# Attention over heads on one core: context quarters in two pieces, reciprocals copied earlier, and blocks ended in halves on ScalarE

### What does this kernel compute?

```python
xn = _layernorm(x, axis=-1)                                   # x: (1, 2048, 128)
Q, K, V = proj(Wq, bq), proj(Wk, bk), proj(Wv, bv)            # 16 heads of 8
scores = jnp.einsum('bhqd,bhkd->bhqk', Q, K) * scale
attn = jax.nn.softmax(scores, axis=1)                         # over the heads
context = jnp.einsum('bhqk,bhkd->bhqd', attn, V)
attn_out = jnp.einsum('bsd,ed->bse', context, Wo) + bo
...
return x + attn_out + ffn(xn)                                 # sigmoid routing, top 2 of 8, shared expert
```

### What was edited?

Context of a step is written in two pieces (one quarter, then three) and not in three (one, two, one), so that the last quarter stands ahead of the sums over heads. ScalarE copies a step's reciprocal to PSUM right after the exponentials, ahead of the copy of the sums; TensorE's sums wait for that copy, and VectorE's probabilities wait for the copy of the sums. The end of a block is cut into halves of the context bank and spread over steps 4 to 8 of the next block: ScalarE copies a half out, lays the residual rows in its place, TensorE projects onto them, ScalarE copies the result out and zeroes the half. VectorE's residual addition is gone but for the last block. Two bodies instead of one stand ahead of each loop of the later blocks.

```diff
--- before.py
+++ after.py
@@ -220,6 +220,8 @@
         s_pg = sem("probs_of_gpsimd_ready")
         s_pv = sem("context_added")
         s_ctx = sem("context_copied")
+        s_seed = sem("rows_laid_under_projection")
+        s_open = sem("context_half_zeroed")
         s_proj = sem("output_projected")
         s_fin = sem("output_ready")
         s_out = sem("output_written")
@@ -345,14 +347,38 @@
             with eng.Fori(1, PAIRS) as pair:
                 body(0, pair, False)
 
             for qb in range(1, NB - 1):
                 body(qb, 0, True)
-                with eng.Fori(1, PAIRS) as pair:
+                body(qb, 1, False)
+                with eng.Fori(2, PAIRS) as pair:
                     body(qb, pair, False)
             body(NB - 1, 0, True)
-            with eng.Fori(1, PAIRS - 1) as pair:
+            body(NB - 1, 1, False)
+            with eng.Fori(2, PAIRS - 1) as pair:
                 body(NB - 1, pair, False)
             body(NB - 1, PAIRS - 1, False)
+        COPY, SEED, OUT, ZERO = (QS, QS + 2), (QS, QS + 3), (QS + 1, QS + 4), (QS + 2, QS + 4)
+        ENDING = range(QS, QS + 5)
+        def step_of_block(j, qb, pair):
+            if not isinstance(qb, int) or not isinstance(pair, int) or qb == 0:
+                return None
+            return pair * BODY + j
+        def half_bank(half):
+            return ps_c[:, 2 * P * half:2 * P * half + 2 * P]
+        def halves_to(qb, half):
+            return 2 * (qb - 1) + half + 1
 
         block = ctx.enter_context(nc.Block())
 
@@ -427,7 +453,7 @@
 
             def store(qb):
 
-                sp.wait_ge(s_fin, qb + 1)
+                sp.wait_ge(s_fin, 2 * qb + 2)
                 dst = out[bass.ds(qb * QBLK, QBLK), :].rearrange("(t p) d -> p t d", p=P)
                 sp.dma_start(dst, o_sb[:, :, :]).then_inc(s_out, 16)
 
@@ -449,7 +475,7 @@
             sp.wait_ge(s_pv, UNITS - 2 * QS)
             stage_v(KT - 1, 1)
             for half in range(2):
-                sp.wait_ge(s_fin, NB + half)
+                sp.wait_ge(s_fin, halves_to(NB, half))
                 first = (NB - 1) * QBLK + 2 * P * half
                 sp.dma_start(out[first:first + 2 * P, :].rearrange("(t p) d -> p t d", p=P),
                              o_sb[:, 2 * half:2 * half + 2, :]).then_inc(s_out, 16)
@@ -670,6 +696,8 @@
 
             def reciprocal_to_psum(u, k, count):
 
+                wait(act, s_p, u)
                 act.wait_ge(s_r, count)
                 act.copy(r_of(k), in_pair(rr, k)).then_inc(s_rc, 1)
 
@@ -682,10 +710,35 @@
 
             act.preload_act_table_set("natural_log_exp_and_others")
 
-            def context_out(uc, qb):
-                act.wait_ge(s_pv, uc + 1)
-                act.copy(ctxT[:, :], ps_c[:, :]).then_inc(s_ctx, 1)
+            def end_of_block(qb, at):
+                act.wait_ge(s_pv, qb * PER_BLOCK + at - CTX_LAG + 1)
+                if at in ZERO and at not in OUT:
+                    zero(qb, ZERO.index(at))
+                if at in COPY:
+                    half = COPY.index(at)
+                    act.copy(ctxT[:, 2 * P * half:2 * P * half + 2 * P], half_bank(half)).then_inc(s_ctx, 1)
+                if at in SEED:
+                    half = SEED.index(at)
+                    rows = x_sb[:, (qb - 1) * QS + 2 * half:(qb - 1) * QS + 2 * half + 2, :]
+                    act.wait_ge(s_ctx, halves_to(qb, half))
+                    act.wait_ge(s_base, 4)
+                    act.copy(half_bank(half), rows.rearrange("p t d -> p (t d)")).then_inc(s_seed, 1)
+                if at in OUT:
+                    half = OUT.index(at)
+                    act.wait_ge(s_proj, halves_to(qb, half))
+                    wait(act, s_out, 16 * (qb - 1))
+                    act.copy(o_sb[:, 2 * half:2 * half + 2, :].rearrange("p t d -> p (t d)"), half_bank(half)
+                             ).then_inc(s_fin, 1)
+                    if at in ZERO:
+                        zero(qb, half)
+            def zero(qb, half):
+                act.wait_ge(s_fin, halves_to(qb, half))
+                act.copy(half_bank(half).rearrange("p (t n) -> p t n", n=P),
+                         zeros[:, :].unsqueeze(1).broadcast_to([P, 2, P])).then_inc(s_open, 1)
 
             def step(u0, j, qb, pair, first):
                 u = u0 + j
@@ -710,13 +763,15 @@
                 act.wait_ge(s_sub01, u + 1)
                 act.activation(e[:, 0:1024], own_heads(par), ACT.Exp, scale=SCALE).then_inc(s_e01, 1)
                 pairs = qb * (PER_BLOCK // 2) + pair * (BODY // 2)
+                if exists(u - LAG) and not (isinstance(u, int) and u - LAG >= LAST):
+                    reciprocal_to_psum(u - LAG, j - LAG, pairs + (j - LAG) // 2 + 1)
+                if step_of_block(j, qb, pair) in ENDING:
+                    end_of_block(qb, step_of_block(j, qb, pair))
                 if j % 2 == 1 and exists(u - 3) and not exact(u - 3):
                     add_two(pairs + (j - 3) // 2 + 1)
                 if exists(u - 1):
 
                     z_to_sbuf(u - 1, j - 1, pairs + (j - 1) // 2 - 1)
-                if exists(u - LAG) and not (isinstance(u, int) and u - LAG >= LAST):
-                    reciprocal_to_psum(u - LAG, j - LAG, pairs + (j - LAG) // 2 + 1)
                 if isinstance(u, int) and u == UNITS - 2:
 
                     act.wait_ge(s_e01, UNITS - 1)
@@ -724,8 +779,6 @@
                     act.copy(last_pair_of(LAST), pair_of(rr, LAST)).then_inc(s_rc, 2)
                 if exists(u - 1):
                     rough_reciprocal(u - 1, j - 1)
-                if first and j == CTX_LAG - 1 and not (isinstance(qb, int) and qb == 0):
-                    context_out(u - CTX_LAG, qb - 1)
 
             blocks(act, step)
             act.wait_ge(s_rl, 1)
@@ -892,8 +945,9 @@
 
             def probabilities(u, k):
 
                 dve.wait_ge(s_rc, u + 1)
+                dve.wait_ge(s_zc, u + LAG)
                 r = r_of(k).unsqueeze(1).broadcast_to([P, H, P])
                 e = ex[:, k % EBUF, :].rearrange("p (h n) -> p h n", n=P)
                 dve.tensor_tensor(e, e, r, ALU.mult).then_inc(s_p, 1)
@@ -906,14 +960,6 @@
                 e = ex[:, u % EBUF, 0:P * h].rearrange("p (h n) -> p h n", n=P)
                 dve.tensor_tensor(e, e, r, ALU.mult).then_inc(s_p, 1)
 
-            def finish(qb):
-                dve.wait_ge(s_proj, qb + 1)
-                wait(dve, s_out, 16 * qb)
-                rows = x_sb[:, bass.ds(qb * QS, QS), :].rearrange("p t d -> p (t d)")
-                dve.tensor_tensor(o_sb[:, :, :].rearrange("p t d -> p (t d)"), rows, ps_c[:, :],
-                                  ALU.add).then_inc(s_fin, 1)
             def last_reciprocals(u):
 
                 dve.wait_ge(s_rr, u + 2)
@@ -926,7 +972,7 @@
 
             def finish_half(half):
 
-                dve.wait_ge(s_proj, NB + half)
+                dve.wait_ge(s_proj, halves_to(NB, half))
                 if half == 0:
                     dve.wait_ge(s_out, 16 * (NB - 1))
                 rows = x_sb[:, (NB - 1) * QS + 2 * half:(NB - 1) * QS + 2 * half + 2, :]
@@ -956,8 +1002,6 @@
                     add_mlp(DOWN_ORDER[u // 2], u // 2 + 1)
                 if by_vector(u):
                     z_of_first(u)
-                if first and j == CTX_LAG - 1 and not (isinstance(qb, int) and qb == 0):
-                    finish(qb - 1)
 
             blocks(dve, step)
             last_reciprocals(LAST_EXACT)
@@ -1165,9 +1209,8 @@
                         pe.wait_ge(s_v[(k // QS) % 2], 16 * (qb * PAIRS + pair + (-1 if k < 0 else 0) + 1))
                 if opens:
 
-                    wait(pe, s_fin, qb)
-                    if isinstance(qb, int) and qb == 0:
-                        pe.wait_ge(s_base, 4)
+                    pe.wait_ge(s_base, 4)
                     pe.matmul(ps_c[:, :], zeros[:, :], neg_ident[:, :].unsqueeze(1).broadcast_to(
                         [P, 4, P]), start=True, stop=True, skip_group_check=True)
                 s = k % QS
@@ -1186,7 +1229,10 @@
                 if isinstance(u, int) and u == BY_VECTOR:
                     pe.wait_ge(s_z, BY_VECTOR)
 
-                wait(pe, s_p, min(u - LAG + 1, LAST) if isinstance(u, int) else u - LAG + 1)
+                wait(pe, s_rc, min(u - LAG + 2, LAST) if isinstance(u, int) else u - LAG + 2)
+                if isinstance(u, int) and u - LAG + 1 >= LAST:
+                    pe.wait_ge(s_p, LAST)
                 for h in range(4):
                     ins = pe.matmul(z_of(k), ident[:, :],
                                     sum4[:, k % 2, P * h:P * h + P], start=(h == 0), stop=(h == 3))
@@ -1200,14 +1246,25 @@
                                     start=(h == 0), stop=(h == H - 1))
                 ins.then_inc(s_z, 1)
 
-            def project(qb):
-                pe.wait_ge(s_ctx, qb + 1)
-                for t in range(QS):
+            def project_half(qb, half):
+                pe.wait_ge(s_seed, halves_to(qb, half))
```

(25 more changed lines are left out.)

### What does the profiler show before the change?

One profiled execution on the slowest core, in us unless ns is written; L12 is line 12 of the kernel. 1 busy time (PEld: TensorE's weight loads), 2 busy tenths in 40 slices (PEclk: granted clock), 3 DMA queues, 4 the chain that ended last, 5 costly groups with the idle time before them and its releaser, 6 DMA issues.

```text
span 1220.4 us, 38927 instructions
## 1 busy us (share of the span) xinstructions
PE 1207.0 (99%) x15742; PEld 782.7 (64%) x15742; DVE 1185.8 (97%) x669; ACT 865.0 (71%) x1980; POOL 1132.2 (93%) x811
## 2 busy tenths in 40 slices
PE   8999999999999999999999999999999999999998
PEld 4367666666666666666666666666666666666666
DVE  8579999999999999999999999999999999999998
ACT  5456777777776777777777677777777677777774
POOL 4638999999999999999999999999999999999997
PEclk9999999999999999999999999999999999999999
DMA  2510110010011100000010110011011101000100
GB/s 81 128 62 12 38 37 29 26 37 37 27 67 39 41 24 37 37 27 28 37 70 35 39 37 28 27 37 37 27 50 54 40 27 37 37 27 28 37 28 19
DMA packets 32995, 47.73 MB, mean 39 GB/s; under 512 B 14384, under 2 KB 18608, under 8 KB 32944
## 3 DMA queue, kind: packets, MB, share of 16 engines
q1 hardware_dynamic: 32512, 46.60, 10.9%
q10 hardware_dynamic: 432, 0.40, 0.1%
HBM read 26.03 MB, written 4.19 MB: 25 GB/s over the span
## 4 chain that ended last, share of the span: by engine, by line
PE 75%; DVE 21%; issue 2%; ACT 2%; DMA 0%; POOL 0%; DVEq 0%; SPq 0%; ACTq 0%
PE context_bank L1177 20%; PE scores L1119 18%; PE normalizers L1191 17%; PE scores L1149 14%; DVE mx L891 10%; DVE ex L899 9%; PE scores L1090 2%; PE scores L1069 1%; PE context_bank L1033 1%; ACT ex L705 0%; PE scores L1074 0%; DMA x_sb<-x 0%; ACT ex L708 0%; DVE rt L942 0%; PE scores L1199 0%
## 5 line engine op out<-in xcount | busy, mean ns | idle before, releaser
L562 POOL TENSOR_TENSOR xnT<-ex 128x1024 f32<-128x1024 f32 x255 | 601.2, 2358 | 43.4 <-ACT ex L711 40.4
L891 DVE TENSOR_REDUCE mx<-scores 128x128 bf16<-128x2048 f32 x256 | 584.3, 2282 | 2.6 <-PE scores L1119 2.4
L899 DVE TENSOR_TENSOR ex<-ex,normalizers 128x2048 f32<-128x2048 f32 x250 | 568.9, 2276 | 0.0
L1177 PE MATMUL context_bank<-ex,v_st 128*32 128x128 f32 x8192 | 377.6, 281 | 0.9 <-DVE ex L907 0.9
L570 POOL TENSOR_TENSOR w_sb<-xnT 128x512 f32<-128x512 f32 x250 | 319.6, 1278 | 19.6
L1119 PE MATMUL scores<-q_st,k_st 72*128 72x128 bf16 x4096 | 326.2, 221 | 2.1 <-ACT ex L705 0.9
L1119 PEld LDWEIGHTS scores<-q_st,k_st 72*128 72x128 bf16 x4096 | 231.4, 97 | 111.3 <-issue 89.7
L1191 PE MATMUL normalizers<-w_sb,ident 128*128 128x128 f32 x2000 | 289.2, 288 | 0.5 <-DVE ex L899 0.5
L1177 PEld LDWEIGHTS context_bank<-ex,v_st 128*32 128x32 f32 x8192 | 178.8, 109 | 161.4 <-issue 105.1
L1191 PEld LDWEIGHTS normalizers<-w_sb,ident 128*128 128x128 f32 x2000 | 242.1, 191 | 49.1 <-issue 48.3
L1149 PE MATMUL scores<-mx,neg_ident 128*128 128x512 bf16 x1024 | 265.2, 382 | 1.8 <-DVE mx L891 1.6
(11 more groups left out here) (140 smaller groups left out, 317.0 us busy)
## 6 DMA issues: line engine op xcount, KB each, us to landing
k_st<-k_parts SPq DMA_DIRECT2D x64, 288.0 KB
v_st<-v_pad SPq DMA_DIRECT2D x64, 256.0 KB, 2.3
q_st<-q_parts SPq DMA_DIRECT2D x48, 96.0 KB
k_parts<-ex SPq DMA_DIRECT2D x12, 128.0 KB, 2.0
q_parts<-ex SPq DMA_DIRECT2D x12, 128.0 KB, 2.0
x_sb<-x SPq DMA_DIRECT2D x4, 256.0 KB, 5.0
out<-hid SPq DMA_DIRECT2D x3, 256.0 KB, 2.4
w_sb<-w SPq DMA_DIRECT2D x1, 640.0 KB, 3.8
```

The costliest lines, as they stand in the source:

```text
L562: pool.tensor_tensor(sum2[:, j % 2, :], e[:, 0:1024], e[:, 1024:2048], ALU.add).then_inc(s_pair, 1)
L891: dve.tensor_reduce(mx[:, par, :], all_heads(par), AX.X, ALU.max).then_inc(s_m, 1)
L899: dve.tensor_tensor(e, e, r, ALU.mult).then_inc(s_p, 1)
L1177: ins = pe.matmul(ps_c[32 * jj:32 * jj + 32, P * s:P * s + P], v_st[:, (k // QS) % 2, h, :], ex[:, k % EBUF, P * h:P * h + P], start=False ...
```

### How fast was the old version?

| | |
|---|---|
| median time | 1222.34 us |
| profiled execution, its own time | 1222.38 us |
| profiled execution, span of the records | 1220.4 us |
| busy: TensorE (PE) / VectorE (DVE) / GpSimd (POOL) / ScalarE (ACT) | 99% / 97% / 93% / 71% |
| VectorE maximum, L891, x256 | 2282 ns mean |
| VectorE probabilities, L899, x250 | 2276 ns mean |
| VectorE idle before the two, in all | 2.6 us and 0.0 us |
| TensorE sums over heads, L1191, x2000 (8 a step) | 289.2 us busy, 288 ns mean |
| ScalarE copy of the reciprocal, L674, x250 | 273 ns mean |
| granted TensorE clock | 1.0 of full speed |

### Did it help?

About level: a run takes 0.44% more time than it did.

The changed kernel takes 1227.7 us (median of six, 1227.1 to 1229.41) against 1222.34 us; the ratio is 1.0044, with a 95% interval of 1.0031 to 1.0057. It is slower by 5.4 us, where 1218.5 us was predicted.

What follows compares the result with a forecast made beforehand. VectorE was taken to bound an ordinary step at about 4.40 us, TensorE and the reciprocal chain nearly as tight. 1222.3 - 2.9 (block ends) - 1 (first block) = 1218.4 us; predicted 1218.5, range 1212 to 1230.

Steps and rivals of the forecast that it cites:

- I take the step as unchanged: Ordinary step: early copy and the quarter ahead of the sums nearly cancel, so its time neither grows nor shrinks.
- two moves: Ordinary step: early copy takes 0.27 us out between sums and probabilities; a 0.42 us quarter, half hidden, goes ahead of sums.
- The way to the other side: Ordinary steps: sums 0.3 us later, 250 steps each 0.05 us longer, 1231.5 us; chance of slower by over 0.2%: 0.28.
- The ends of blocks: Three block ends: VectorE's 1.09 and 0.69 us losses go, about 0.8 us idle a block comes instead; 2.9 us saved.
- The estimate of 0.15 us a step: TensorE, halves' projection steps: merging context pieces gives back 0.15 us, leaving about 0.4 us of VectorE idle per half.
- The first block: First block, steps said to run slightly longer: the shorter TensorE queue may give back about 1 us.

### Why was the prediction wrong?

It said that the kernel would take 1218.5 us: 2.9 us saved at the ends of blocks, about 1 us in the first block, and nothing gained or lost in an ordinary step. Measured were 1227.7 us, 5.4 us more than before.

**The step that failed: "I take the step as unchanged".** A looped step grew from 4.397 to 4.423 us in the mean, 4.7 us over the 184 looped steps, and this is the main cause of the slower kernel. With the order of the ordinary steps alone put back, and the new ends of blocks kept, the kernel took 1222.64 us, 5.1 us less than the changed one (0.7 us of that lies ahead of the first step, where the edit does nothing). With VectorE's added second wait taken out of the ordinary steps as well, it took 1221.18 us, and the 184 looped steps were back within 0.3 us of before.

The prediction let two moves cancel: the copy of the reciprocal leaves the chain between sums and probabilities (0.27 us less), and a context quarter enters ahead of the sums (0.42 us, half hidden). They nearly did. The sums, held by the early copy and the quarter, began 0.61 to 0.69 us after the maximum instead of 0.41. The copy's leaving gave back 0.16 us and not 0.27, because its record had begun 0.11 us before that of the copy of the sums ended. In all, the last input of the probabilities came at 2.09 to 2.13 us instead of 2.05, where VectorE is ready for it at 2.20 (step by step, from the traces). What the forecast of the step put at nothing is the added wait. Before, VectorE waited once for its probabilities and began 0.03 us behind the copy in the looped steps where that was late; in the changed kernel it waits twice, one wait is an instruction of its own, and it began 0.10 us behind. So a chain that ended at 2.13 us gave probabilities at 2.23 instead of 2.20 us and a step of 4.44 us. Alternate looped steps paid this, 2.3 us. Neither the later chain (2.13 + 0.03) nor the longer hand-over (2.05 + 0.10) would pass 2.20 us alone; this is worked out from the rows, and the changed kernel with a single wait was not run. In its ordinary steps ScalarE makes the reciprocal's copy ahead of the copy of the sums, so that the wait for the second would seem to imply the first; dropping the first was not tried.

Another 2.1 us went at the turns of the loops, where one pass ends and the next begins: there the later sums put ScalarE's reciprocal 0.16 us later and the first exponential behind it 0.14 us (a step of 4.52 us instead of 4.40 in the first block).

The two moves also each hold the sums by themselves. With the quarters put back and the early copy kept, the sums still began at about 0.66 us and the kernel took 1267.45 us; with the copy put back and the two pieces kept, they began at 0.59 us and it took 1242.21 us. Neither can be named as the whole cost; each alone is dearer than both together, and both together are still dearer than the old order. Why a wait keeps copy and sums apart at all: they go to one PSUM bank, and in every looped step of the changed kernel the copy had ended before the sums began (at 0.55 and 0.69 us after the maximum in the long step), as the wait demands. The Trainium skill, "PSUM — Partial Sum Buffer", section "PSUM bank collisions raise a hardware error", says that two engines must not touch one bank and quadrant at once, also at different addresses; no run here shows such a collision, and dropping the wait was not tried.

**The way to the other side that the prediction named was right in kind.** It had the sums start 0.3 us later, the copy's removal give back 0.27 us "less one more semaphore", each of 250 steps 0.05 us longer, and 1231.5 us in the end. The sums started 0.20 to 0.28 us later, the semaphore counted, and the mean looped step grew by about half as much as that, 0.026 us.

**The ends of blocks: right in size, and in part given back.** Forecast were 0.8 us of delay a block instead of 1.78 us, 2.9 us saved. Five ending steps take 22.87 us where five steps of straight code, as the bodies written out ahead of the loops run it (4.425 us each in the kernel before), take 22.12 us: 0.75 us. That the sum came so close is partly luck: the two steps with a projection cost 0.27 us each and not 0.4, and the three others, put at nothing, 0.06 to 0.07 us each. The estimate of 0.15 us a step that merging the pieces gives back to TensorE had no row behind it, and no run here shows it. The additional straight body costs 0.03 us a step for eight steps, so that with the ordinary steps put back 2.2 us were saved at the three ends; in the changed kernel itself it was 1.2 us. The kernel with the ordinary steps put back still was no faster than before, because VectorE still waited twice ahead of the probabilities; without that second wait in ordinary steps it took 1221.18 us (ratio to before 0.9987, 0.9978 to 0.9996). The Trainium skill, "Perfetto Trace Analysis", section "Identifying Dependency Chains", says that an instruction that waits on several engines may have semaphore instructions with the further waits put in ahead of it. The trace agrees that a wait stands as an instruction of its own (209 EVENT_SEMAPHORE ahead of 250 probabilities of the changed kernel), here with both waits on one engine, ScalarE.

**The first block: a misreading.** The prediction gave back 1 us in a first block "whose steps run slightly longer". The steps ahead of its end run at 4.42 to 4.43 us, but they are straight code and no pace of the block's own: those ahead of every end run so; the first block's loop ran at 4.397 us like the others, and there was nothing to give back. The first 16 steps of the changed kernel took 73.69 us against 72.67, 1.0 us more.

**Open.** The start to the first maximum took 68.9 to 69.0 us in some profiles and 69.6 us in others, without following the edits, so 0.7 us of the 5.4 us is not accounted for by the steps. One step after the last end took 4.79 us, and why straight code is slower than looped code is not shown either.

### What carries over to other kernels?

A chain that feeds a saturated engine has to be charged to the last hand-over: write down by how much each input of the saturated engine is early, add the hand-over itself, and a reordering that takes more than that is paid in step after step. Do not add lengths of records that overlap: a copy of 0.27 us was worth 0.16 us at the end of its chain. Count the waits that a change adds: one that another wait already implies is not free, and where two are needed it matters which of them comes late.

### What did the runs show of the hardware?

The same step ran at 4.397 us in looped code and at 4.425 us in straight code, in every straight body of the kernel before but the very first, which has other work. At a loop's turn in the first block ScalarE lost 0.17 us between its last operation and the next exponential, which cost nothing until that operation ended 0.16 us later.

VectorE's hand-over depended on where the late wait stood. With one wait the probabilities began 0.03 us behind the ScalarE copy in the 17 looped steps of two kernels (seven and ten) where that copy held them up. With two, they began 0.10 us (changed kernel, more in five steps) to 0.12 us (ordinary steps put back) behind where the late wait was an instruction of its own ahead of it, and 0.03 us where that instruction's wait was long satisfied and the probabilities themselves waited for the late copy.
